# Five small ScalarE negations of a mean, against a subtraction on GpSimd that reads the mean where it stands

## What was changed

ACT's five steps `minus_mean2:0`, `:1`, `:2`, `minus_mean3:0`, `:1`, their tiles and their semaphores go. POOL's norm subtracts the mean, read from column 3t+1 of the table of moments, where it added the negated mean. Its wait for ACT's semaphore goes too; its wait for `rstd` stays. The order of all other steps is as it was.

```diff
 SCALAR = ...
-    cand:3.1 minus_mean2:0 r_gate:2.3 ... cand:1.3 h2:0 ...
+    cand:3.1 r_gate:2.3 ... cand:1.3 h2:0 ...
-    z_gate:2.4 cand:2.4 minus_mean2:1 leaky_t1:0 ... h2:1 minus_mean2:2 tanh:0
-    state_hi:3.4 ht_hi:3.4 minus_mean3:0 m_hi:3.4 h2:2 ...
+    z_gate:2.4 cand:2.4 leaky_t1:0 ... h2:1 tanh:0
+    state_hi:3.4 ht_hi:3.4 m_hi:3.4 h2:2 ...
-    leaky_t1:2 h2:3 weights_t0:2 minus_mean3:1 weights_t1:2 q:0 ...
+    leaky_t1:2 h2:3 weights_t0:2 weights_t1:2 q:0 ...
...
                 def norm_of(layer, out, source):
                     def step(g, k):
-                        pool.wait_ge(minus_mean_set[layer], at(f"minus_mean{layer}", g))
                         pool.wait_ge(rstd_set[layer], at(f"rstd{layer}", g))
                         for t in range(NT):
-                            last = pool.tensor_scalar(tiles(out[g], t), tiles(source[g], t), minus_mean[layer][g][:, t:t + 1],
-                                                      rstd[layer][g][:, t:t + 1], ALU.add, ALU.mult)
+                            last = pool.tensor_scalar(tiles(out[g], t), tiles(source[g], t), moments_of[layer][g][:, 3 * t + 1:3 * t + 2],
+                                                      rstd[layer][g][:, t:t + 1], ALU.subtract, ALU.mult)
                         last.then_inc(y_set[layer], 1)
...
-                def minus_mean_of(layer):
-                    def step(g, k):
-                        mean = moments_of[layer][g].rearrange("p (t s) -> p t s", s=3)[:, :, 1]
-                        act.wait_ge(stats_set[layer], at(f"stats{layer}", g))
-                        act.activation(minus_mean[layer][g], mean, ACT.Copy, scale=-1.0).then_inc(minus_mean_set[layer], 1)
-                    return step
```

More of the change, by code:

```diff
@@ L80 @@
     cand:2.2 z_gate:0.4 cand:0.4 m_hi:3.1 m_hi:1.3 r_gate:3.1 state_hi:2.3 ht_hi:2.3 r_gate:1.3 z_gate:3.1 m_hi:2.3
-    cand:3.1 minus_mean2:0 r_gate:2.3 z_gate:1.3 state_hi:3.2 ht_hi:3.2 cand:1.3 h2:0 z_gate:2.3 cand:2.3 m_hi:3.2
+    cand:3.1 r_gate:2.3 z_gate:1.3 state_hi:3.2 ht_hi:3.2 cand:1.3 h2:0 z_gate:2.3 cand:2.3 m_hi:3.2
     state_hi:1.4 ht_hi:1.4 r_gate:3.2 state_hi:2.4 ht_hi:2.4 m_hi:1.4 z_gate:3.2 cand:3.2 r_gate:1.4 raised_t0:0
     m_hi:2.4 raised_t1:0 z_gate:1.4 ht_hi:3.3 cand:1.4 leaky_t0:0 r_gate:2.4 state_hi:3.3 m_hi:3.3 weights_t0:0
-    z_gate:2.4 cand:2.4 minus_mean2:1 leaky_t1:0 r_gate:3.3 weights_t1:0 z_gate:3.3 cand:3.3 h2:1 minus_mean2:2 tanh:0
-    state_hi:3.4 ht_hi:3.4 minus_mean3:0 m_hi:3.4 h2:2 raised_t0:1 raised_t1:1 r_gate:3.4 h3_hi:0 leaky_t0:1 z_gate:3.4
+    z_gate:2.4 cand:2.4 leaky_t1:0 r_gate:3.3 weights_t1:0 z_gate:3.3 cand:3.3 h2:1 tanh:0
+    state_hi:3.4 ht_hi:3.4 m_hi:3.4 h2:2 raised_t0:1 raised_t1:1 r_gate:3.4 h3_hi:0 leaky_t0:1 z_gate:3.4
     cand:3.4 weights_t0:1 h3_turned:0 leaky_t1:1 weights_t1:1 raised_t0:2 raised_t1:2 hops3:0 leaky_t0:2 tanh:1
-    leaky_t1:2 h2:3 weights_t0:2 minus_mean3:1 weights_t1:2 q:0 h3_hi:1 tanh:2 h3_turned:1 raised_t0:3 raised_t1:3
+    leaky_t1:2 h2:3 weights_t0:2 weights_t1:2 q:0 h3_hi:1 tanh:2 h3_turned:1 raised_t0:3 raised_t1:3
     leaky_t0:3 hops3:1 weights_t0:3 leaky_t1:3 h3_hi:2 weights_t1:3 h3_turned:2 hops3:2 tanh:3 q:1 q:2 h3_hi:3
@@ L196, in build @@
         moments_of = [each(f"moments_of{k}", NT * 3) for k in range(4)]
-        minus_mean = [each(f"minus_mean{k}", NT) for k in range(4)]
         rstd, var_eps = [each(f"rstd{k}", NT) for k in range(4)], [each(f"var_eps{k}", NT) for k in range(4)]
@@ L215, in build @@
             "weights_sum gate_w_set gate_hi_set gate_lo_set gate_u5_set gate_b_set cheb3_set minus_att_set")
-        stats_set, var_eps_set, rstd_set, minus_mean_set, y_set = (
-            [sem(f"{n}{k}") for k in range(4)] for n in ("stats_set", "var_eps_set", "rstd_set", "minus_mean_set", "y_set"))
+        stats_set, var_eps_set, rstd_set, y_set = (
+            [sem(f"{n}{k}") for k in range(4)] for n in ("stats_set", "var_eps_set", "rstd_set", "y_set"))
         y_dve_set = [sem(f"y_dve_set{k}") for k in range(4)]
@@ L781, in _ @@
                     "ht_hi": ht_high, "m_hi": m_high, "r_gate": r_step, "z_gate": z_step, "cand": cand_step,
-                    "raised_t0": raised_of(0), "raised_t1": raised_of(1), "leaky_t0": leaky_of(0), "leaky_t1": leaky_of(1), "minus_mean2": minus_mean_of(2), "minus_mean3": minus_mean_of(3), "h2": h2_step, "weights_t0": weights_of(0), "weights_t1": weights_of(1), "tanh": tanh_step, "h3_hi": h3_high, "h3_turned": h3_turned_step,
+                    "raised_t0": raised_of(0), "raised_t1": raised_of(1), "leaky_t0": leaky_of(0), "leaky_t1": leaky_of(1), "h2": h2_step, "weights_t0": weights_of(0), "weights_t1": weights_of(1), "tanh": tanh_step, "h3_hi": h3_high, "h3_turned": h3_turned_step,
                     "hops3": hops3_step, "q": q_step,
```

## The program it belongs to

```python
h = jnp.maximum(_layernorm(x), 0.0); x = x + gnn0(h, adj)   # two Chebyshev hops, weights, relu
h = jnp.maximum(_layernorm(x), 0.0); x = x + gnn1(h, adj)   # five gated recurrent steps
h = jnp.maximum(_layernorm(x), 0.0); x = x + gnn2(h, a)     # attention: scores, norm, leaky relu, softmax, sigmoid
h = jnp.maximum(_layernorm(x), 0.0); x = x + gnn3(h, adj)   # three powers of adj, weights
def _layernorm(x, eps=1e-5):
    m, v = jnp.mean(x, -1), jnp.var(x, -1)                  # kept dimensions
    return (x - m) / jnp.sqrt(v + eps)
```

## Baseline

| | |
|---|---|
| time of the kernel, median of 3 | 109.71 us |
| time of the profiled execution | 109.76 us |
| span of its slowest core (core 5) | 108.0 us |
| spans of the 8 cores | 106.8 to 108.0 us |
| granted TensorE clock | 1.000 on all cores but core 0 (0.998) |
| busy: PE, DVE, ACT, POOL | 102.6, 83.5, 75.6, 46.8 us |
| chain that ended last | PE 80%, DVE 7%, issue 5%, ACT 3%, POOL 2% |

### Profiler output for the unedited kernel

One profiled execution on the slowest core, in us unless ns is written; L12 is line 12 of the kernel. 1 busy time (PEld: TensorE's weight loads), 2 busy tenths in 40 slices (PEclk: granted clock), 3 DMA queues, 4 the chain that ended last, 5 costly groups with the idle time before them and its releaser, 6 DMA issues.

```text
span 108.0 us, 2453 instructions; the slowest of 8 cores (106.8 to 108.0 us)
## 1 busy us (share of the span) xinstructions
PE 102.6 (95%) x768; PEld 97.1 (90%) x768; DVE 83.5 (77%) x261; ACT 75.6 (70%) x213; POOL 46.8 (43%) x89
## 2 busy tenths in 40 slices
PE   7999999999999999999999999999979978999991
PEld 7998989999999999999999999997769868999990
DVE  0469597976689879797999988999987997894601
ACT  4245527797786797779786696899738997793420
POOL 4219899822909044205062552506868255220200
PEclk9999999999999999999999999999999999999999
DMA  1899100000000000000000000000000000001021
GB/s 52 179 263 317 77 0 6 0 0 0 6 6 3 0 0 0 6 0 0 0 0 0 6 3 0 0 0 0 3 6 0 0 0 3 0 6 49 15 82 49
DMA packets 2504, 3.07 MB, mean 28 GB/s; under 512 B 539, under 2 KB 1980, under 8 KB 2492
## 3 DMA queue, kind: packets, MB, share of 16 engines
q1 hardware_dynamic: 2204, 2.73, 8.7%
q10 hardware_dynamic: 288, 0.20, 0.6%
HBM read 2.40 MB, written 0.52 MB: 27 GB/s over the span
## 4 chain that ended last, share of the span: by engine, by line
PE 80%; DVE 7%; issue 5%; ACT 3%; POOL 2%; DVEq 0%; POOLq 0%; ACTq 0%
PE psum L814 12%; PE psum L832 7%; PE psum L833 7%; PE psum L837 7%; PE psum L994 7%; PE psum L807 7%; PE psum L821 6%; PE psum L827 6%; PE psum L847 5%; PE psum L1101 3%; PE psum L1047 3%; ACT scores L719 2%; PE psum L1085 2%; PE psum L1094 2%; POOL rstd L367 1%
## 5 line engine op out<-in xcount | busy, mean ns | idle before, releaser
L386 POOL TENSOR_TENSOR state_lo<-state,state_hi 128x256 fp32r<-128x256 f32 x20 | 15.3, 772 | 31.2 <-ACT state_hi L691 31.0
L832 PE MATMUL psum<-m_hi,gate_hi 128*128 128x256 f32 x60 | 18.7, 312 | 0.0
L837 PE MATMUL psum<-m_lo,gate_hi 128*128 128x256 f32 x60 | 16.8, 286 | 0.0
L833 PE MATMUL psum<-m_hi,gate_lo 128*128 128x256 f32 x60 | 16.7, 280 | 0.0
L367 POOL TENSOR_TENSOR rstd<-var_eps,minus_half 128x2 f32<-128x2 f32 x16 | 11.9, 749 | 10.8 <-DVE var_eps L448 10.3
L704 ACT ACTIVATE r_gate<-psum,gate_b 128x256 f32<-128x256 f32 x20 | 9.5, 476 | 6.5 <-PE psum L837 6.4
L994 PE MATMUL psum<-rh,gate_u 128*128 128x256 f32 x40 | 11.9, 378 | 0.0
L832 PEld LDWEIGHTS psum<-m_hi,gate_hi 128*128 128x128 f32 x60 | 11.3, 189 | 0.1
L833 PEld LDWEIGHTS psum<-m_hi,gate_lo 128*128 128x128 f32 x60 | 11.3, 189 | 0.1
L837 PEld LDWEIGHTS psum<-m_lo,gate_hi 128*128 128x128 f32 x60 | 11.2, 188 | 0.1
L814 PE MATMUL psum<-adj_tr_hi,ht_hi 128*128 128x256 f32 x40 | 11.0, 299 | 0.0
(11 more groups left out here) (156 smaller groups left out, 301.7 us busy)
## 6 DMA issues: line engine op xcount, KB each, us to landing
gate_raw<-gates SPq DMA_DIRECT2D x1, 512.0 KB, 6.8
weight_raw<-weight SPq DMA_DIRECT2D x1, 448.0 KB, 5.9
x<-x SPq DMA_DIRECT2D x3, 128.0 KB, 5.7
out<-x SPq DMA_DIRECT2D x3, 128.0 KB, 1.7
theta_raw<-theta SPq DMA_DIRECT2D x1, 320.0 KB, 6.0
adj_nat<-adj SPq DMA_DIRECT2D x2, 128.0 KB, 3.2
adj_tr<-adj_t SPq DMA_DIRECT2D x1, 256.0 KB, 5.3
x<-x ACTq DMA_DIRECT2D x1, 128.0 KB, 3.4
```

Of the source, the lines that this page charges most:

```text
L386: pool.tensor_tensor(state_lo[g], state[g], state_hi[g].bitcast(F32), ALU.subtract).then_inc(state_lo_set, 1)
L832: pe.matmul(out, gate_hi[:, which, :], v_hi, start=start, stop=False, skip_group_check=True)
L833: return pe.matmul(out, gate_lo[:, which, :], v_hi, start=False, stop=False, skip_group_check=True)
L837: return pe.matmul(out, gate_hi[:, which, :], v_lo, start=False, stop=False, skip_group_check=True)
```

## On the chip

The kernel now needs 1.6% more time.

The changed kernel took 111.47 us (median of 4 runs, 111.44 to 111.54), against 109.71 us for the kernel before on the same chip (three runs, 109.64 to 109.72). The ratio is 1.0159 (95% interval 1.0147 to 1.0171): 1.76 us slower, outside the predicted range. All cores of the changed kernel had the full clock. The profiled core is core 4, with a span of 109.7 us; that of before was core 5 with 108.0 us.

What follows compares the result with a forecast made beforehand. TensorE bounds the whole, but from about 69 to 91 us the chain runs through VectorE, ScalarE and GpSimd. About 0.05 us at 81, 0.1 at 90, perhaps part of 0.1 at 74.6: 0.15 off, to 109.55 us (109.2 to 109.9, 8 in 10).

Steps and rivals of the forecast that it cites:

- The norm takes 0.87 us for two tiles with either arithmetic.: GpSimd's late norms: 0.87 us for two tiles whether the mean is subtracted or its negation added, so no change there.
- The strongest way to the other side: ScalarE a tenth ahead reorders engines, or strided-table subtraction is slower; two late norms lose 0.15 us each: 110.0 us; slower chance 0.18.
- ScalarE's five operations are worth about 0.15 us on the path.: Removing ScalarE's negations gains about 0.05 us at 81, 0.1 at 90, perhaps part of 0.1 at 74.6: 0.15 us off.
- On GpSimd nothing gets shorter.: GpSimd's norm starts 0.18 us after rstd, its last releaser, in every case, so dropping the ScalarE wait gains nothing there.
- What happens before the stretch from 69 to 91 us cannot reach the end: Only the removed operations in or at the edge of that stretch, all five but the first, can affect the end.
- ScalarE's step m_hi at 81 us: m_hi waits for TensorE's sum, ending 81.28 us, which hides nearly all the negation; at most some 0.05 us to gain.

## Review

### Why the prediction was wrong

The kernel became 1.6% slower (111.47 against 109.71 us, ratio 1.0159, interval 1.0147 to 1.0171), where 109.55 us had been forecast and a loss of over 0.2% had been given 0.18. **The main cause is the subtraction itself: on GpSimd a tensor_scalar with a subtract took 802 ns for 128x128 where one with add took 447.** With that one word put back to add, all else of the change kept (the normed tiles are then off by twice the mean, the amount of work is the same), the kernel took 109.73 us, against 109.77 for the kernel before on the same chip.

- *"The norm takes 0.87 us for two tiles with either arithmetic."* This is the step that failed. It was read off rows that held only add-multiply, and carried over to subtract-multiply, of which the trace of before had no GpSimd instance. With the subtraction two tiles took 1.58 to 1.70 us in four of the five norms and 2.29 in the first, 0.55 to 1.14 us more than before. Appended instructions measured alone gave the same: 480 against 798 ns with the scalar in its own tile, 458 against 805 ns from the table of moments, and 571 against 1245 ns at 256 columns, so the cost is by the column. A change of GpSimd's arithmetic had been put at nothing in the sum, and it was all of the loss.
- *The strongest way to the other side: engines that meet in another order, or subtracting from the strided table is slower, for 110.0 us.* The side was right and the parts were off. The order has no share in the loss, as the run with add shows (109.73 us with the same order), and the table has none (458 ns with add). The price was not 0.15 us at two norms: by GpSimd's timeline the loss came in three stretches of 0.8, 0.7 and 0.3 us, at the first norm, the three of the middle and the last. With the subtraction in the first norm alone the kernel took 110.18 us, in the three of the middle alone 110.53, in the last alone 109.81, in none 109.73. These medians add up to 1.33 us only, because of the near tie of two engines told below: between cores that stand alike in it, the first norm cost 0.8 to 0.9 us and the last 0.2 to 0.3, and the three of the middle cost about 1.3 us on the cores on which that tie costs nothing and 0.8 on the others, which set the time.
- *ScalarE's five operations are worth about 0.15 us on the path.* They were worth nothing that could be told from none: 0.04 us, with an interval of 0.9983 to 1.0002. That interval reaches to a gain of 0.19 us, so 0.15 us is neither shown nor ruled out. That ScalarE's step m_hi at 81 us stood behind TensorE and not behind the negation was right: in the run with add and no negations it still started right after TensorE's sum (81.10 us, sum over at 81.06).
- *"On GpSimd nothing gets shorter."* A small miss. The norm now follows rstd by some 0.1 us instead of 0.18, with subtract and with add alike. With the wait for ScalarE and the separate tile kept and the subtraction made, the gap was 0.18 again. The missing wait may be the reason, but the place of the mean changed together with it, and no run parts the two. Five times 0.08 us did not show in the time.
- *What happens before the stretch from 69 to 91 us cannot reach the end* (the first of the five was left out for that reason). The slow norm at 61 us lay before that stretch and still cost 0.8 us: TensorE waited 0.63 us for its tile. It had been off the chain, but with only 0.34 us to spare (over at 62.67 us, taken up at 63.01), and it grew by 1.14 us.

What stays open: with ScalarE's operations kept and only the subtraction made, the kernel took 112.40 us in the one run with every clock full, 0.9 us more than with them removed, although removing them from the fast kernel gave nothing. On a core of the kernel with the operations kept that had the full clock, the extra time stands in two of GpSimd's norms: the third took 1.81 us for two tiles in place of 1.58 and started 0.1 us later behind rstd, and the fourth, the last layer's norm of graph 0, took 2.08 us in place of 1.59, after another 0.1 us. The fourth began at 83.69 us, 0.02 us before an operation of VectorE with two inputs from SBUF; a collision as told below could explain its 0.5 us, but this was not tried. Why the third took longer is open too.

### What to carry to other kernels

A removed instruction is worth at most what the chain says, and a changed operation has to be priced by a row of that very operation on that very engine: if the trace has none, the estimate is missing a number, not confirming that nothing changes. In GpSimd's tensor_scalar keep to add and multiply, as far as the forms measured here go: a negated scalar made elsewhere, in 0.20 us on an engine with room, was the cheaper half of the bargain here.

### What the runs showed of the hardware

- GpSimd's tensor_scalar: from 128 to 256 columns, add-multiply rose from 480 to 571 ns (0.7 ns a column) and subtract-multiply from 798 to 1245 ns (3.5 ns a column). A subtraction in the second place (812 ns) costs as much as in the first. The Trainium skill, "GPSIMD Engine Reference", section "Engine selection", calls one-input add, multiply and max on this engine roughly line-rate. The traces can agree with that for add and multiply alone, at 0.7 ns a column: the slope with a subtract, 3.5 ns a column, is five times as steep.
- No such price shows in GpSimd's tensor_tensor, which takes two tiles. In the kernel before, at 128x256, a subtraction (`state_lo`) took 737 ns in the median of twenty and an add (`cheb`) 734 ns:

```profile
L386 POOL TENSOR_TENSOR state_lo<-state,state_hi x20: 724/737/1002, 19.7 to 79.4; 128x256 fp32r<-128x256 f32 x20
```

```profile
L325 POOL TENSOR_TENSOR cheb<-theta_raw 128x256 f32<-128x256 f32 x1 | 0.7, 734 | 0.0
```

- Two operations that start 0.03 us apart on VectorE and GpSimd made one of them late, and which one differs from core to core: VectorE's took 1.03 us and GpSimd's 0.72, or 0.42 and 0.98. Where GpSimd's `state_lo` began only after VectorE's was over, it took 0.74. The Trainium skill, "SBUF — State Buffer", section "Who interferes with whom", says that a VectorE instruction with two inputs from SBUF contends with a GpSimd one that reads SBUF, and that issue order decides which of them is blocked. The traces agree that one of the two is held up. By the recorded starts VectorE's came first on both cores, by 0.03 us, and it was the late one on the first; at this distance the recorded order does not tell who loses. Since the kernel's time is that of its slowest core, one core on which VectorE's is late can be enough: that fits ten runs of the kernel with the subtraction in the last norm alone, from 109.44 to 110.01 us, where four of the changed kernel, in which VectorE's is over (81.20 us) before GpSimd's starts (81.25 us), lie within 0.10 us.
- TensorE's granted clock fell to 0.53 over 88 to 91 us on one core of the kernel that kept ScalarE's operations and subtracted, and it began to fall in the 3 us before (0.91), in which TensorE was busy for 2.32; another core of the same execution was as busy there and stayed at full clock. The runs with such a core took about 1.2 us more than the one without (113.58 against 112.40 us).
